# Attention and mixture-of-experts block: routing weights by DMA through a DRAM scratch, and routing logits in four packed passes

## What was changed

The routing logits of a batch take four matmuls instead of six: the high and the low part of the gate weights lie side by side in one stationary tile (32 columns each, the other 64 are zero), which meets the high and the low part of the input. The two 32-row halves of the result are added by a matmul with two stacked identities, which takes the place of the transposes. The weights are turned in f32, without the bf16 split. They are stored to a scratch in DRAM by one DMA, and twelve DMAs for each batch (three rounds of four) read them back, each row spread over 32 partitions. The selection matmuls and their ScalarE copies are gone. The first round covers groups 0 and 1, the second groups 2 to 5, the third groups 6 and 7. The order of the first steps, and the steps beside which batch 1 is normed and routed, are moved.

```diff
+ROUNDS = (0, 2, 6, 8)
...
-        ATT_BANKS = ((0, 1, 2, 3), (4, 4, 1, 1))
+        ATT_BANKS = ((0, 1, 2, 3), (7, 7, 6, 6))
...
-        FIRST = 14
+        FIRST = 16
...
+            def spread(b, n):
+
+                groups = slice(ROUNDS[n], ROUNDS[n + 1])
+                rows = comb_rows[b].rearrange("(g q) t -> q g t", q=4)
+                for q in range(4):
+                    sp.dma_start(weight_tiles[b][32 * q:32 * (q + 1), groups, :],
+                                 rows[q, groups].partition_broadcast(32)).then_inc(weights_in[b][n], 16)
+
+            for b in range(BATCHES):
+                sp.wait_ge(combT_ready, b + 1)
+                sp.dma_start(comb_rows[b], combT[:, b, :]).then_inc(comb_stored, 16)
+                sp.wait_ge(comb_stored, 16 * (b + 1))
+                spread(b, 0)
+                spread(b, 1)
+                if b == 0:
+                    sp.wait_ge(att_psum, banks_done(ATT_BANKS, 1, TILES - 1))
+                spread(b, 2)
...
             def route(b):
...
-                split_product(bank(BANK_LOGITS[b]),
-                              [((gwH[:, k, :], gwL[:, k, :]), (zH[:, b, k, :], zL[:, b, k, :]))
-                               for k in range(KD)], low=(zL_ready, KD * (b + 1))).then_inc(logits_psum, 1)
+                for k in range(KD):
+                    product(bank(BANK_LOGITS[b]), gw[:, k, :], zH[:, b, k, :], k == 0, False)
+                pe.wait_ge(zL_ready, KD * (b + 1))
+                for k in range(KD):
+                    mm = product(bank(BANK_LOGITS[b]), gw[:, k, :], zL[:, b, k, :], False, k == KD - 1)
+                mm.then_inc(logits_psum, 1)
...
             def turn_logits(b):
...
-                    mm = nc.tensor.transpose(bank(BANK_TURNED_LOGITS[b])[:, t * EXPERTS:(t + 1) * EXPERTS],
-                                             logits_T(b)[:, t * P:(t + 1) * P], ident[0:EXPERTS, 0:EXPERTS])
+                    mm = product(bank(BANK_TURNED_LOGITS[b])[:, t * EXPERTS:(t + 1) * EXPERTS],
+                                 logits_T(b)[:, t * P:(t + 1) * P], stack[:, :])
...
             def turn_weights(b):
 
-                pe.wait_ge(parts_ready, b + 1)
-                dst = bank(BANK_COMB)[0:SPLITS * EXPERTS, :].bitcast(BF16)
+                pe.wait_ge(comb_ready, b + 1)
                 for t in range(TILES):
-                    mm = nc.tensor.transpose(dst[:, t * P:(t + 1) * P],
-                                             parts[:, b, t].rearrange("p s e -> p (s e)"), ident_bf[:, :])
+                    mm = nc.tensor.transpose(bank(BANK_COMB)[0:EXPERTS, t * P:(t + 1) * P], comb[:, b, t, :], ident)
                 mm.then_inc(combT_psum, 1)
-
-            def spread_weights(b, groups):
-
-
-                pe.wait_ge(combT_ready, b + 1)
-                for g in groups:
-                    n = b * GROUPS + g
-                    if g >= 2:
-                        pe.wait_ge(weights_ready, n - 1)
-                    product(bank(BANK_FREE + g % 2), sel[:, g * P:(g + 1) * P], combT[:, b, :]).then_inc(weights_psum, 1)
...
             gate(0, 1, 1)
+            turn_weights(0)
             pe.wait_ge(shifted_ready, 1)
             up(0, 1, 1)
-            turn_weights(0)
             projection(1, range(2))
-            pe.wait_ge(sel_in, 16)
-            spread_weights(0, range(2))
-            gate(0, 0, 2)
-            up(0, 0, 2, first_product)
-            spread_weights(0, range(2, 4))
-            pe.wait_ge(silu_ready, 2)
+            pe.wait_ge(combT_ready, 1)
             projection(1, range(2, TILES))
-            pe.wait_ge(att_biased, TILES + 2)
+            gate_up(0, 0, 2, first_product)
+            gate_up(0, 1, 3, first_product)
             down(0, 0, start=True)
-            spread_weights(0, range(4, 6))
-            pe.wait_ge(att_biased, 2 * TILES)
-            gate_up(0, 1, 3, first_product)
-            spread_weights(0, range(6, 8))
             down(1, 1)
             down(0, 2)
...
             beside = {
-                8: turn_input,
-                11: lambda: turn_logits(1),
+                9: turn_input,
+                12: lambda: turn_logits(1),
             }
             for s in range(4, FIRST):
                 gate_up(0, s % 2, s)
-                if s == 11:
+                if s == 12:
                     route(1)
...
-            for n, s in enumerate(range(CHUNKS - 4, CHUNKS)):
+            for s in range(CHUNKS - 4, CHUNKS):
                 gate_up(0, s % 2, s)
-                spread_weights(1, range(2 * n, 2 * n + 2))
                 down((s - 1) % 2, s - 1)
...
+            weights_turned(0)
             silu(0, 0)
-            weights_turned(0)
             silu(1, 1)
             split_gu(3, 1, 3)
-            weights_spread(0, range(2))
+            split_dn(1, 1, 1)
             high_glu(0, 0)
-            split_dn(1, 1, 1)
-            weights_spread(0, range(2, 4))
             high_glu(1, 1)
             silu(0, 2)
-            weights_spread(0, range(4, 6))
             split_dn(2, 0, 2)
...
+            def weights_here(b, groups):
+
+                for n in range(len(ROUNDS) - 1):
+                    if ROUNDS[n] < groups:
+                        dve.wait_ge(weights_in[b][n], 4 * 16)
...
             softmax(0)
-            split_weights(0)
             times_up(0, 0)
             times_up(1, 1)
-            projection(1, range(2))
+            projection(1, range(TILES))
+            take_stats(LN_ATT[1], rows(att, 1), range(TILES), lambda t: dve.wait_ge(att_biased, TILES + t + 1))
             times_weight(0, 0)
             low_glu(0, 0)
             times_weight(1, 1)
             low_glu(1, 1)
-            projection(1, range(2, TILES))
```

More of the change, by code:

```diff
@@ L60, in attention_moe_kernel @@
         bias_sb = sb("bias_sb", [P, 3 * D_MODEL])
-        gw_sb = sb("gw_sb", [P, KD, P])
+        gw_sb = sb("gw_sb", [P, KD, EXPERTS])
         w_raw = sb("w_raw", [P, CHUNKS, W_CHUNK])
@@ L64, in attention_moe_kernel @@
         mats = sb("mats", [P, 2 * P + HEADS_PART])
-        sel = sb("sel", [SPLITS * EXPERTS, GROUPS * P], BF16)
         ident = mats[:, 0:P]
@@ L68, in attention_moe_kernel @@
         head_cols = mats[:, 2 * P:2 * P + HEADS_PART]
-        ident_bf = sb("ident_bf", [P, P], BF16)
         y_sb = sb("y_sb", [P, BATCHES, TILES, D_MODEL])
@@ L88, in attention_moe_kernel @@
         zeros = sb("zeros", [P, 512], BF16)
-        gwH = sb("gwH", [P, KD, P], F32R)
-        gwL = sb("gwL", [P, KD, P], F32R)
+        gw = sb("gw", [P, KD, P], F32R)
+        stack = sb("stack", [2 * EXPERTS, EXPERTS])
         top8 = sb("top8", [P, BATCHES, TILES, TOP_K])
@@ L100, in attention_moe_kernel @@
         comb = sb("comb", [P, BATCHES, TILES, EXPERTS])
-        rest = sb("rest", [P, BATCHES, 2, TILES, EXPERTS])
-        parts = sb("parts", [P, BATCHES, TILES, SPLITS, EXPERTS], BF16)
-        combT = sb("combT", [SPLITS * EXPERTS, BATCHES, TOKENS], BF16)
+        combT = sb("combT", [EXPERTS, BATCHES, TOKENS])
+        comb_rows = nc.dram_tensor("comb_rows", (BATCHES, EXPERTS, TOKENS), F32, kind="Internal").ap()
         zH = sb("zH", [P, BATCHES, KD, TOKENS], F32R)
@@ L136, in logits_T @@
         def logits_T(b):
-            return y_sb[0:EXPERTS, b].rearrange("p t d -> p (t d)")[:, 0:TOKENS]
-        BANK_G, BANK_U, BANK_Y, BANK_FREE = 0, 2, 4, 6
+            return y_sb[0:2 * EXPERTS, b].rearrange("p t d -> p (t d)")[:, 0:TOKENS]
+        BANK_G, BANK_U, BANK_Y = 0, 2, 4
         BANK_LOGITS, BANK_TURNED_LOGITS = (1, 6), (3, 7)
@@ L179, in attention_moe_kernel @@
         gw_in = sem("gw_in")
-        sel_in = sem("sel_in")
         ffn_in = [sem(f"ffn_in{n}") for n in range(W_GROUPS)]
@@ L184, in attention_moe_kernel @@
         gw_zeroed = sem("gw_zeroed")
+        gw_ready = sem("gw_ready")
+        stack_ready = sem("stack_ready")
         zeroed = sem("zeroed")
@@ L229, in attention_moe_kernel @@
         exp_ready = sem("exp_ready")
-        parts_ready = sem("parts_ready")
+        comb_ready = sem("comb_ready")
         combT_psum = sem("combT_psum")
         combT_ready = sem("combT_ready")
-        weights_psum = sem("weights_psum")
-        weights_ready = sem("weights_ready")
+        comb_stored = sem("comb_stored")
+        weights_in = [[sem(f"weights_in{b}_{n}") for n in range(len(ROUNDS) - 1)] for b in range(BATCHES)]
         guH_ready = sem("guH_ready")
@@ L284, in _ @@
             sp.dma_start(w_att[:, :, QKV:], w_qkvo[:, :, QKV:]).then_inc(wo_in, 16)
-            sp.wait_ge(gw_zeroed, 1)
-            sp.dma_start(gw_sb[:, :, 0:EXPERTS], gate_w).then_inc(gw_in, 16)
-            sp.dma_start(sel[:, :], c_sel).then_inc(sel_in, 16)
+            sp.dma_start(gw_sb[:, :, :], gate_w).then_inc(gw_in, 16)
             for g in range(W_GROUPS):
@@ L300, in _ @@
         def _(pool):
-            nc.gpsimd.memset(gw_sb[:, :, :], 0.0).then_inc(gw_zeroed, 1)
+            nc.gpsimd.memset(gw[:, :, 2 * EXPERTS:].bitcast(F32), 0.0).then_inc(gw_zeroed, 1)
```

(78 more changed lines are left out.)

## The computation

```python
x = x + layernorm(attention(layernorm(x)))            # x: 2 x 512 x 256, f32
x = x + layernorm(moe(layernorm(x)))

def moe(z):                                           # 32 experts, top 8, inner width 96
    probs = softmax(z @ gate_w.T)
    top_w, top_i = top_k(probs, 8)
    top_w = top_w / sum(top_w)
    comb = zeros((tokens, 32)); comb[rows, top_i] += top_w
    g = einsum('th,ehi->eti', z, gate_proj)
    u = einsum('th,ehi->eti', z, up_proj)
    o = einsum('eti,eih->eth', silu(g) * u, down_proj)
    return einsum('eth,te->th', o, comb)
```

## The kernel as it stood

| | |
|---|---|
| time, median of 3 runs | 269.33 us (267.66 to 269.44) |
| span of the profiled execution, first to last instruction | 265.9 us; its own time is one of this kernel's and is not listed apart |
| TensorE matmuls (PE) | 251.5 us busy, 95% of the span, 1156 |
| VectorE (DVE) | 175.9 us busy, 66% |
| ScalarE (ACT) | 135.2 us busy, 51% |
| GpSimd (POOL) | 123.5 us busy, 46% |
| mean granted TensorE clock | 0.994 of full speed |
| longest waits of matmuls | 1.4 us (turning the expert input of batch 1, at 88.5 us), 1.2 us, 1.2 us |
| wait of the turn of the batch 0 weights for the last bf16 part | 0.6 us |
| one DMA issue on SyncE | 0.43 to 0.62 us |

### Its profile

The page is one execution under the profiler, slowest core; times in us unless marked ns, Lnnn a source line. Parts: engine busy times, 40 slices in busy tenths (PEclk is TensorE's granted clock), DMA queues, the critical chain, the costliest instruction groups (busy, mean ns, idle before and its releaser), DMA issues.

```text
span 265.9 us, 3788 instructions
## 1 busy us (share of the span) xinstructions
PE 251.5 (95%) x1156; PEld 201.6 (76%) x1156; DVE 175.9 (66%) x363; ACT 135.2 (51%) x265; POOL 123.5 (46%) x113
## 2 busy tenths in 40 slices
PE   8799989999999799999999999999999999999980
PEld 2687868777888687877887778888888888888760
DVE  3966877777699663876565547875455565565655
ACT  3463443765645654744547755554553545535421
POOL 2311331134655555237556353657555566555511
PEclk9999999999999999999999999999999999999997
DMA  6999910000000000000000000110000000000002
GB/s 201 305 423 427 420 78 2 0 0 1 2 0 1 0 0 2 0 0 0 0 0 0 4 0 0 43 41 0 0 0 0 0 0 0 0 0 0 0 0 79
DMA packets 5165, 13.50 MB, mean 51 GB/s; under 512 B 961, under 2 KB 4161, under 8 KB 4385
## 3 DMA queue, kind: packets, MB, share of 16 engines
q1 hardware_dynamic: 5152, 13.35, 13.1%
HBM read 12.30 MB, written 1.05 MB: 50 GB/s over the span
## 4 chain that ended last, share of the span: by engine, by line
PE 68%; DVE 16%; ACT 6%; issue 5%; POOL 1%; DMA 1%; DVEq 0%; POOLq 0%; ACTq 0%
PE psum L378 39%; PE psum L367 27%; DVE glu L1043 4%; DVE glu L1047 2%; DVE x_sb L900 2%; ACT glu L722 2%; PE psum L393 2%; DVE stats L868 2%; DVE rest L1030 1%; DMA x_sb<-in_x 1%; ACT split L695 1%; ACT guH L690 1%; POOL rstd L308 1%; DVE y_sb L888 1%; ACT split L728 1%
## 5 line engine op out<-in xcount | busy, mean ns | idle before, releaser
L312 POOL TENSOR_TENSOR guL<-w_raw,guH 128x512 fp32r<-128x512 f32 x48 | 62.5, 1303 | 94.6 <-ACT guH L690 94.6
L378 PE MATMUL psum<-zH,guH 128*128 128x512 f32 x192 | 75.8, 395 | 0.3 <-POOL guL L312 0.3
L367 PE MATMUL psum<-split 128*128 128x512 f32 x288 | 74.3, 395 | 0.5 <-ACT split L728 0.5
L378 PE MATMUL psum<-zH,guL 128*128 128x512 f32 x192 | 74.8, 389 | 0.0
L728 ACT CAST split<-glu 128x512 fp32r<-128x512 f32 x48 | 29.8, 621 | 68.4 <-DVE glu L1047 66.0
L367 PEld LDWEIGHTS psum<-split 128*128 128x128 f32 x288 | 53.9, 188 | 12.7 <-issue 0.9
L316 POOL TENSOR_TENSOR split<-w_raw,split 128x256 fp32r<-128x256 f32 x48 | 50.0, 1042 | 20.8 <-ACT split L695 20.8
L378 PE MATMUL psum<-zL,guH 128*128 128x512 f32 x192 | 59.2, 389 | 0.0
L1037 DVE TENSOR_TENSOR split<-glu,split 128x512 fp32r<-128x512 f32 x48 | 33.5, 699 | 29.9 <-ACT split L728 29.7
L378 PEld LDWEIGHTS psum<-zH,guH 128*128 128x128 f32 x192 | 36.0, 188 | 8.7 <-POOL guL L312 0.7
L378 PEld LDWEIGHTS psum<-zL,guH 128*128 128x128 f32 x192 | 36.0, 188 | 7.6
(11 more groups left out here) (105 smaller groups left out, 202.9 us busy)
## 6 DMA issues: line engine op xcount, KB each, us to landing
w_raw<-in_ffn_w SPq DMA_DIRECT2D x6, 1536.0 KB, 17.0
x_sb<-in_x SPq DMA_DIRECT2D x4, 256.0 KB, 3.8
w_att<-in_w_qkvo SPq DMA_DIRECT2D x4, 256.0 KB, 4.5
out<-att SPq DMA_DIRECT2D x8, 128.0 KB, 1.8
bias_sb<-in_bias_rows SPq DMA_DIRECT2D x1, 384.0 KB, 4.9
sel<-in_c_sel SPq DMA_DIRECT2D x1, 192.0 KB, 5.2
mats<-in_c_mats SPq DMA_DIRECT2D x1, 132.0 KB, 4.2
gw_sb<-in_gate_w SPq DMA_DIRECT2D x1, 32.0 KB, 5.1
```

Source lines behind the costliest of these rows:

```text
L312: nc.gpsimd.tensor_tensor(guL[:, j, :], w_raw[:, c, 0:GU], guH[:, j, :], ALU.subtract).then_inc(guL_ready, 1)
L367: return nc.tensor.matmul(dst, lhs, rhs, start=start, stop=stop)
L378: mm = nc.tensor.matmul(dst, a, right[second], start=start and n == 0, stop=stop and n == last)
```

## Forecast, written ahead of the run

TensorE was taken as the bound, its matmuls busy 95% of the span. From 269.3 us, less 4.6 work, 0.6 split wait and 1.0 input-turn wait, plus 1.6 idle, came 264.7, put at 265.0 us, range 262.8 to 268.0.

## Measured

Run time went down by 1.1%.

| | before | after |
|---|---|---|
| time, median | 269.37 us (267.66 to 269.44, 4 runs) | 266.51 us (264.06 to 266.89, 4 runs) |
| ratio, 95% interval | | 0.9892 (0.9856 to 0.9928) |
| profiled execution: span | 265.9 us | 264.3 us (its time: 266.16 us) |
| TensorE matmuls | 1156 | 1144 |
| mean granted TensorE clock | 0.994 | 0.986 |

A forecast was written before the change was run, and what follows sets the result against it.

The forecast's parts named there:

- 4.6 us of saved work: TensorE's work forecast to go: 3.7 us for eight selection pairs, 0.9 us for logit passes, other transposes changing by some tenths.
- TensorE bounds the kernel, and a pair of selection matmuls costs 0.47 us: TensorE matmuls busy 95% of the span; steps with a pair take 4.55 us against 4.08; all eight pairs cost 3.7 us.
- In batch 1 the DMAs have time enough: Batch 1: four steps, over 16 us, fit thirteen issues of some 0.6 us and landings of about 1.8 us; full gain expected.
- The split is off the path, but for 0.6 us: The removed split and copies are VectorE and ScalarE work off the path, except a 0.6 us wait for the last part.
- Two logit passes less save 0.9 us in all, and the other transposes change by some tenths: Routing logits: two passes less in each batch give 4 x 0.23 = 0.9 us; other transposes change by some tenths.
- In batch 0, round one is there at 56.5 us and TensorE stands idle for 1 to 2 us before down of step 2: Batch 0: round one near 56.5 us, first down at 58; steps two and three queue on VectorE and ScalarE, idling TensorE.
- Turning the input of batch 1 a step later removes most of a 1.4 us wait: Turning batch 1's input one step later should remove most of its 1.4 us wait, counted as 1.0 us gained.
- wait for the last part: A 0.6 us wait for the split's last part, the one piece of that removed work taken to be on the path.

## Afterwards

### Why the forecast was right in sum, and where its steps missed

The main cause of the measured gain (266.51 us against 269.37, ratio 0.989) is batch 1. With the weights of batch 1 alone sent by DMA, and all else as before, the kernel took 264.63 us, and from its first logit matmul to the end it took 220.5 us, just as the whole change did, against 223.7 us before (its profile is 1.5 us shorter than that of the change, all of it ahead of that matmul, where the clock fell in one and not in the other). Of these 3.2 us, 2.0 lie where the selection matmuls stood, and 1.36 where the bf16 split stood. Batch 0 and the packed passes together gave nothing. The forecast was 265.0 us within 262.8 to 268.0, and faster; the time lies in that range, but its 4.6 us of saved work and its places were not those that came, and that the sum still held is in part luck.

A step is the work on one chunk: 12 gate and up matmuls, and 6 down matmuls. Stretches are counted from the first logit matmul of batch 0, since the clock at the start moved all that follows by 1.5 us between the two profiles.

- **TensorE bounds the kernel, and a pair of selection matmuls costs 0.47 us.** Right in batch 1, where they were dropped beside a busy TensorE: steps went from 4.55 to 4.08 us, and the stretch from the down of step 18 to that of step 23 from 22.87 to 20.87 us. In batch 0 as many were dropped, and the stretch that held them went only from 24.34 to 24.25 us.
- **In batch 1 the DMAs have time enough.** Right. The store was issued at 141.8 us, the DMA engines were idle again by 155, batch 1's first gate matmuls started at 155.2, and no engine waited for the tiles.
- **The split is off the path, but for 0.6 us.** Missed, and for the good. In batch 1 the five small VectorE operations of the split stood in front of the products of step 14, and two steps took 9.49 instead of 8.16 us. Without the split, they take 4.08 us each: 1.3 us that the forecast did not have.
- **Two logit passes less save 0.9 us in all, and the other transposes change by some tenths.** The saving was right (0.47 us a batch), the tenths were not: adding the two halves by a matmul with stacked identities takes 1.00 us where transposes took 0.37, 0.63 us more in each batch. With six passes and transposes put back the ratio was 0.9878 against 0.9892. The traces have 4 matmul records in 0.43 us for the four transposes, and 8 in 1.07 us for the four plain f32 products.
- **In batch 0, round one is there at 56.5 us and TensorE stands idle for 1 to 2 us before down of step 2.** The idle time came, 1.43 us, but the reason given was another: the forecast had VectorE and ScalarE queued behind the late first round, with landings of 1.8 us as the output stores have. The first round was in place by 58.5 us, or 57.0 by the clock of before, and no engine was seen waiting for it; what came late was the second. The forecast took no account of volume. A batch's tiles are 2.1 MB, the DMA engines were busy for 9 us at 220 GB/s, and the second round landed at 63.8 us, 6.6 us behind its last issue. With the wait for the weights left out in the first eight steps, the stretch from the first logit matmul of batch 0 to the gate matmuls of step 4 fell from 24.25 to 22.88 us; with the second round cut from 1 MB to 0.5 MB it fell to 22.85 us, though VectorE and ScalarE had the same queue of work, and the time from the first logit matmul to the end fell from 220.5 to 219.1 us (the median from 266.51 to 264.01 us, a part of which may be the clock at the start). With the same bytes sent as one row to 128 partitions at a time, which came at about 150 GB/s, TensorE stood idle for 4.28 us, that stretch took 27.89 us, and the kernel 269.12 us: as slow as before the change.
- **Turning the input of batch 1 a step later removes most of a 1.4 us wait.** The wait went, and yet the stretch from the gate of step 4 to the down of step 9, which holds this turn, became 0.33 us longer. TensorE now waits 0.26 and 0.86 us for the low parts that GpSimd makes from ScalarE's high parts; VectorE is busy 9.3 of the 10 us from 80 to 90, as it was 8.9 before. As the traces read, the work on batch 1's norms had set the pace, and moving the matmuls that read it moved the wait; this was not tried by itself.

The part of the sum that failed is the one for batch 0: its saving, and a second round priced without its volume. The forecast gave the stretch from the first logit matmul to the gate of step 4 -1.9 (selection) - 0.5 (logits) - 0.6 (wait for the last part) + 1.6 (idle) = -1.4 us, and the next one, to the down of step 9, -1.0; measured were -0.09 and +0.33, together 2.6 us less gain. The sum of the two logit halves, 0.63 us, is a part of it. With it, and with waits of 1.43 and 0.28 us in place of 1.6, the terms of the first stretch come to -0.6, so 0.5 us of it stays without a name. The unforeseen 1.3 us of the split in batch 1 made up for half of the miss, by luck.

The volume can't be priced by the rate of the weight loads either. In before, from 10 to 30 us, the expert weights moved at 410 GB/s (8.19 MB in 1483 packets); in after, from 55 to 64 us, these tiles moved at 219 GB/s (1.97 MB in 1131 packets), 32 partitions at a time, and both were issued from SyncE. An estimate by the first rate is 5.1 us for the 2.1 MB of a batch, by the second 9.6 us.

### What to carry to other kernels

A matmul that spreads rows and is replaced by DMA turns 64 KB into 2 MB of writes: price it by bytes over the rate that repeated rows reach (120 to 250 GB/s here), not by the latency of another DMA in the trace, and send first, in small rounds, what is used first. Removing work paid where the bounding engine runs back to back for long after it (2.00 us in the stretch with batch 1's selection matmuls); in the stage where its inputs are being made, a wait took the place of the work (0.09 us in the stretch with batch 0's). And look at small operations of an engine that seems idle on average: five of them in one step cost 1.3 us here, about as much as six matmuls of 512 columns (6 x 0.23 us).

### What the runs showed of the hardware

- Rows of 2 KB, each read from DRAM 32 times and written to 32 partitions, moved at 220 GB/s with the DMA engines busy for 0.93 to 1.09 of their time, half the 410 GB/s of the weight loads. One row written to all 128 partitions by each DMA was slower still, 120 to 180 GB/s with the engines 0.3 to 0.7 busy, and the quarters in the order 0, 2, 1, 3 slightly faster, 238 to 246 GB/s from 57 to 61 us. Packets of 1.1 KB on average moved at 303 GB/s (5 to 8 us of before, engines 0.91 busy), so the length of the rows does not explain the low rate. Whether the few partitions or the repeated reads of one row set the 220 GB/s is open, as no run changed one of them alone.
- In three places where VectorE and GpSimd ran beside each other, the one that began later took longer. A VectorE subtraction of 128x128 that began 0.19 us after a GpSimd operation took 1.27 us, and 0.29 us a moment later; a multiply of 128x512 that began 0.12 us after one took 1.16 us. In the profile of the change the multiply began 0.01 us before the GpSimd operation, and took 0.69 us, but the GpSimd operation 1.28 us instead of 0.74. None of the three was tried by itself.
- The clock after the idle gap at the start differs from run to run. Of nine runs of the kernel before, three had a mean granted clock of 0.993 to 0.995 and took 267.75 to 267.94 us, and six had 0.988 or 0.989 and took 269.24 to 269.73 us. In the profiles the clock fell after gaps of 2.65 and 2.33 us, and did not after gaps of 1.43, 2.73, 2.79, 2.81 and 2.98 us (and 1.64 us, where the turns began in two parts), so the length of the gap alone does not decide. It makes 1.5 us of the difference between two single traces, as much as the effects that one looks for. The four runs of the change had 0.981, 0.986, 0.986 and 0.990, and only one of 0.986 has a trace; whether the clock of the others also fell later is not shown. In windows of 1 us, the clock of after read 0.52, 0.50, 0.50 and 0.78 from 8 to 12 us, and 1.00 in those from 0 to 8 and from 12 to 16 us.
- A wait of TensorE for 1.43 us in the midst of work left the clock at full; one of 2.04 us at the same place, with the six passes, was followed by a window (66 to 68 us) at 0.50, and six matmuls took 2.67 instead of 1.62 us; behind one of 4.28 us the windows from 66 to 72 us were at 0.50. A late input can cost more than its wait.
